# Fused layernorm, attention and gated FFN on eight cores: load order, wait distances and step numbers of the prologue

### What does this kernel compute?

```python
# x: (4, 2048, 4096); H = 32 heads of D = 128, 8 KV heads
xn = _layernorm(x, axis=-1)
# attention
q = _rope(xn @ wq + bq); k = _rope(xn @ wk + bk); v = xn @ wv + bv     # k, v repeated 4 times
scores = einsum('bqhd,bkhd->bhqk', q, k) / sqrt(D)
s = einsum('bhqk,bkhd->bqhd', softmax(scores), v)
# FFN with sparsemax-routed LoRA (E = 8 experts, rank R = 16)
base_out = einsum('bsd,od->bso', xn, W_base) + b_base
weights = sparsemax(einsum('bsd,ed->bse', xn, W_router) + b_router)
h = einsum('bsd,edr->bser', xn, lora_A)
g = silu(base_out + einsum('bser,bse,ero->bso', h, weights, lora_B))
return x + s * g
```

### What does the change do?

In phase one GpSimd issues x2 and the third block of value weights without waiting for x0. Then x3 and the fourth block follow when x0 has landed, with the other weights, x4 and x5 right behind. From x6 on each load waits for the tile three before it, where it was four before it up to x7 and five from x8 on. The second half of Q's first weights (`wtmp`) is issued as soon as the values are done, ahead of the centring of tile 13 and of both rope tables. VectorE copies the column sums of the low-rank weights after two of the four first tiles instead of after all four. The value product of the last tile waits for an earlier sum of squares. The three parts of the sparsemax go from steps 34, 42, 50 to 26, 30, 38, the transposes of its result from 60 to 50 and their copy from 61 to 53; ScalarE has an exp of one element at step 52. In the last head the four gate fills are spread over 55 steps instead of 52.

```diff
--- before.py
+++ after.py
@@ -63,7 +63,7 @@
             spread(list(range(f0, f0 + n)), list(range(base, base + 64)))
         else:
             for b in range(4):
-                spread([f0 + b], list(range(base + (0, 10, 24, 38)[b], base + (10, 24, 38, 52)[b])))
+                spread([f0 + b], list(range(base + (0, 10, 25, 40)[b], base + (10, 25, 40, 55)[b])))
         f0 += n
     return steps, done
 
@@ -301,11 +301,12 @@
                 wv_load(k)
                 if k == 0:
                     e.dma_start(out=c_id[:], in_=i128).then_inc(s_id, 16)
-                if k >= 1:
-                    e.wait_ge(s_x[k - 1], 16)
+                if k == 2:
+                    e.wait_ge(s_x[0], 16)
             e.dma_start(out=law3.rearrange("p fc c -> p (fc c)"), in_=law).then_inc(s_law, 16)
             for t in range(4, NT):
-                e.wait_ge(s_x[t - 4] if t < 8 else s_x[t - 5], 16)
+                if t >= 6:
+                    e.wait_ge(s_x[t - 3], 16)
                 if t == 15:
                     e.wait_ge(s_row, 4)
                     e.wait_ge(s_rw, 16 * 4)
@@ -320,11 +321,11 @@
             e.dma_start(out=wslot[0][:, 0:2048], in_=wblk[0][:, 0:2048]).then_inc(s_w[0], 16)
             e.dma_start(out=wslot[1][:, 0:2048], in_=wblk[0][:, 2048:4096]).then_inc(s_w[1], 16)
             e.dma_start(out=wslot[2][:, 0:2048], in_=wblk[1][:, 0:2048]).then_inc(s_w[2], 16)
+            e.wait_ge(s_v, NT)
+            e.dma_start(out=wtmp, in_=wblk[1][:, 2048:4096]).then_inc(s_w[3], 16)
+            e.dma_start(out=c_cos, in_=cosf).then_inc(s_cs, 16)
+            e.dma_start(out=c_sin, in_=ssin).then_inc(s_cs, 16)
             centre(NT - 3)
-            e.wait_ge(s_v, NT)
-            e.dma_start(out=c_cos, in_=cosf).then_inc(s_cs, 16)
-            e.dma_start(out=wtmp, in_=wblk[1][:, 2048:4096]).then_inc(s_w[3], 16)
-            e.dma_start(out=c_sin, in_=ssin).then_inc(s_cs, 16)
             centre(NT - 2)
             e.wait_ge(s_row, NT)
             e.dma_start(out=c_m32[:], in_=m32).then_inc(s_m32, 16)
@@ -514,13 +515,13 @@
             e.drain()
             e.wait_ge(s_bv, 16)
             for t in range(4):
+                if t == 2:
+                    e.wait_ge(s_csa, 1)
+                    e.tensor_copy(csa, bank[3][:, 0:138]).then_inc(s_csc, 1)
                 value_mean(t)
                 value_out(t)
-            e.wait_ge(s_csa, 1)
-            e.tensor_copy(csa, bank[3][:, 0:138]).then_inc(s_csc, 1)
-            e.drain()
-            token_mean(0)
-            token_mean(1)
+                if t >= 2:
+                    token_mean(t - 2)
             for t in (4, 5):
                 add_first(t)
                 add_second(t)
@@ -708,11 +709,11 @@
                 if st == 22:
                     e.wait_ge(s_cst, 64)
                     e.tensor_scalar(c_bh[:], c_bb[:], 0.5, None, ALU.mult).then_inc(s_bh, 1)
-                if st == 34:
+                if st == 26:
                     sparse_pairs()
-                if st == 42:
+                if st == 30:
                     sparse_mask()
-                if st == 50:
+                if st == 38:
                     sparse_end()
                 for r in ROPE_MU.get(st, ()):
                     scale_fill(ROPES[r])
@@ -851,7 +852,9 @@
                     e.wait_ge(s_rope, r + 1)
                     src = qch[(4 * h + b) % 4] if kind == "Q" else kt[h % 2][:, 512 * b:512 * b + 512]
                     e.activation(qsw, src, AF.Square, bias=0.0, scale=1.0).then_inc(s_sq, 1)
-                if st == 61:
+                if st == 52:
+                    e.activation(c_scr[:], c_eps[:], AF.Exp, bias=0.0, scale=1.0)
+                if st == 53:
                     for k in range(2):
                         e.wait_ge(s_htr, k + 1)
                         e.copy(hwT[:, 1024 * k:1024 * k + 1024], bank[3 + k].bitcast(BF16)).then_inc(s_hwT, 1)
@@ -865,7 +868,7 @@
                 if t in (4, 5):
                     e.wait_ge(s_vadd, t - 3)
                 elif t == NT - 1:
-                    e.wait_ge(s_acc, NT)
+                    e.wait_ge(s_op2, NT - 4)
                 elif t >= 6:
                     e.wait_ge(s_vadd, t - 1)
                 for fc in range(32):
@@ -1061,7 +1064,7 @@
                         e.wait_ge(s_vadd, NT)
                     e.matmul(bank[7][:, 0:16], c_m32[:], part[:, 16 * (r % 2):16 * (r % 2) + 16],
                              start=True, stop=True).then_inc(s_nrm, 1)
-                if st == 60:
+                if st == 50:
                     e.wait_ge(s_id, 16)
                     e.wait_ge(s_hw, 1)
                     for t in range(NT):
```

### What does the profiler show before the change?

The page is one execution under the profiler, slowest core; times in us unless marked ns, Lnnn a source line. Parts: engine busy times, 40 slices in busy tenths (PEclk is TensorE's granted clock), DMA queues, the critical chain, the costliest instruction groups (busy, mean ns, idle before and its releaser), DMA issues.

```text
span 1691.8 us, 36197 instructions; the slowest of 8 cores (1690.2 to 1691.8 us)
## 1 busy us (share of the span) xinstructions
PE 1643.7 (97%) x11608; PEld 919.2 (54%) x11608; DVE 733.5 (43%) x1954; ACT 963.4 (57%) x1493; POOL 239.3 (14%) x293
## 2 busy tenths in 40 slices
PE   4999979999999999999999999999999999999998
PEld 4856534555555555555555555555555555555555
DVE  3688555253543333434524242425424242424252
ACT  3465314655556666655566666554566666666667
POOL 1299741010000000000000000000101010101000
PEclk9999989999999999999999999999999999999999
DMA  9993244434433444435444443444343343343421
GB/s 144 168 169 54 44 70 86 85 84 76 79 84 82 80 84 81 83 72 96 76 88 83 81 85 80 82 91 68 76 85 80 85 80 85 80 85 79 85 73 48
DMA packets 88885, 143.82 MB, mean 85 GB/s; under 512 B 41584, under 2 KB 41600, under 8 KB 86016
## 3 DMA queue, kind: packets, MB, share of 16 engines
q0 software_dynamic: 13968, 61.50, 22.7%
q1 hardware_dynamic: 74736, 80.01, 21.7%
HBM read 177.79 MB, written 16.79 MB: 115 GB/s over the span
## 4 chain that ended last, share of the span: by engine, by line
PE 89%; DMA 4%; DVE 2%; DVEq 2%; issue 2%; ACT 1%; POOL 0%; ACTq 0%; POOLq 0%; SPq 0%
PE pb L1015 55%; PE pb L1032 14%; PE pb L1048 13%; PE pb L872 5%; DMA ar<-wvp 2%; PE pb L932 2%; DMA ar<-ssin 1%; PE pb L1018 1%; DMA xnt<-xt 1%; PE pb L884 0%; DVEq L503 0%; POOL xnt L296 0%; DVE ar L643 0%; DVEq L619 0%; PE pb L907 0%
## 5 line engine op out<-in xcount | busy, mean ns | idle before, releaser
L1015 PE MATMUL pb<-xnt,ar 128*128 128x512 bf16 x4608 | 1167.2, 380 | 9.0 <-DMA ar<-wblk 9.0
L827 ACT ACTIVATE ar<-pb,cneg 128x512 bf16<-128x512 f32 x1024 | 696.5, 686 | 534.0 <-PE pb L1048 526.2
L1015 PEld LDWEIGHTS pb<-xnt,ar 128*128 128x128 bf16 x4608 | 450.7, 98 | 449.1 <-issue 13.1
L1032 PEld LDWEIGHTS pb<-vt,ar 128*128 128x128 bf16 x4096 | 302.1, 98 | 204.3 <-issue 1.8
L1048 PE MATMUL pb<-ar 128*128 128x512 bf16 x1024 | 388.0, 379 | 2.0 <-ACT ar L827 2.0
L1032 PE MATMUL pb<-vt,ar 128*128 128x129 bf16 x4096 | 378.6, 220 | 0.6 <-ACT ar L827 0.4
L695 DVE TENSOR_TENSOR ar<-pb,ar 128x512 f32<-128x512 f32 x144 | 98.9, 687 | 156.4 <-PE pb L1015 84.9
L335 POOL TENSOR_TENSOR root<-bnd,c_half 128x1 f32<-128x1 f32 x64 | 36.4, 568 | 752.5 <-DVE bnd L662 752.5
L701 DVE SCALAR_TENSOR_TENSOR ar<-ar 128x512 bf16<-128x512 f32 x64 | 44.3, 692 | 189.1 <-ACT ar L848 166.2
L872 PE MATMUL pb<-ar,xnt 128*128 128x128 bf16 (+3 forms) x832 | 118.0, 304 | 2.2 <-DVE ar L460 1.9
L596 DVE RECIPROCAL rz<-pb 128x2 f32<-128x2 f32 x128 | 15.2, 160 | 240.8 <-PE pb L1032 238.0
(11 more groups left out here) (114 smaller groups left out, 803.2 us busy)
## 6 DMA issues: line engine op xcount, KB each, us to landing
ar<-rrow SPq DMA_DIRECT2D x144, 256.0 KB, 4.4
ar<-wblk POOLq DMA_DIRECT2D x56, 512.0 KB, 7.2
xnt<-xt POOLq DMA_DIRECT2D x16, 1024.0 KB, 26.4
ar<-xr SPq DMA_DIRECT2D x64, 256.0 KB, 3.1
out<-ar SPq DMA_DIRECT2D x64, 256.0 KB, 3.2
ar<-wblk POOLq DMA_DIRECT2D x16, 544.0 KB, 6.6
ar<-wvp POOLq DMA_DIRECT2D x4, 1024.0 KB, 30.9
ar<-law POOLq DMA_DIRECT2D x1, 1104.0 KB, 28.0
```

The costliest lines, as they stand in the source:

```text
L827: e.activation(exps[n % 4], bank[n % 3], AF.Exp, bias=cneg[:, u % 8:u % 8 + 1], scale=RSC).then_inc(s_exp, 1)
L1015: mm = e.matmul(ps[:].rearrange("p (t c) -> p t c", c=128), wj, xn4[:, 4 * b:4 * b + 4, j, :], start=j == 0, stop=kind != "G" and j == 31)
L1032: mm = e.matmul(bank[3 + k // 2][:, 256 * (k % 2):256 * (k % 2) + 129], exps[m % 4][:, 128 * k:128 * k + 128], vt4[:, i, u // 16, 0:129], ...
```

### What were the times without the change?

| | |
|---|---|
| median of 3 runs | 1695.4 us (1694.42 to 1695.48) |
| profiled execution | 1693.36 us, span of the slowest core 1691.8 us |
| spans and mean granted clock of the cores | 1690.2 to 1691.8 us, 0.993 to 0.996 |
| busy: PE, PEld | 1643.7 us (97%), 919.2 us (54%) |
| busy: ACT, DVE, POOL | 963.4 us (57%), 733.5 us (43%), 239.3 us (14%) |
| PE in 0:20, 20:40, 40:60, 60:80 us | 1.39, 16.73, 17.39, 19.11 us busy |
| PE in 200:220, 220:240, 260:280 us | 11.41, 17.31, 17.64 us busy; granted clock 0.88, 0.86, 1.00 |
| DMA share in 20 to 140 us | 0.97 to 1.04, 162 to 177 GB/s |
| POOL in 80 to 180 us | 19.96 to 20.00 us busy in each 20 us |

### Did it help?

The kernel now needs 0.75% more time.

The kernel after took 1707.87 us (median of 4 runs, 1706.78 to 1708.68) against 1694.91 us for the kernel before on the same chip: 13.0 us slower, ratio 1.0075, 95% interval 1.0062 to 1.0087. In some executions of any of these kernels the cores of one die or both run at a lower clock and take longer; every time given here is the median of the others. The span of the slowest core is 1705.2 us, and the cores lie between 1701.5 and 1705.2 us with granted clocks of 0.989 to 0.991.

The account below looks back on a forecast made before the run. It took transfers to set the head, and TensorE, busy back to back after the first 280 us, the rest. A remaining 1 to 2 us of the hoisted load plus about 1 of small terms gave 1695.4 - 3 = 1692.4 us, range 1684 to 1699.

Parts of the forecast that it names:

- the head gains next to nothing: At the start, transfers limit and TensorE waits 13.4 us for x; earlier issue would gain 0 to 1 us.
- the earlier means of the tokens: Small term in the first 280 us: token means ready sooner, 0.9 us, within about 1 us of small gains.
- the delay of the centrings: On GpSimd, x9 would wait for x6, from 75.30 to about 88 us, moving weight loads from 190.53 to about 202.
- a shift passes whole to the end: After the first 280 us TensorE is busy back to back, so any shift of attention's start reaches the end whole.
- costs TensorE about 5 us near tile 8: Row copies also wait for the later centrings, which would cost TensorE about 5 us near tile 8.
- My sentence on the slower side: If later centrings also held ACT's squares and VectorE's sums, weights would land near 225: about 1700 us; slower, chance 0.18.
- the hoisted load is the real gain: Early issue of Q's second half could remove TensorE's 9.0 us stall at 211.6 us; 1 to 2 us would remain.
- The timing of the loads: Six 0.5 MB loads behind 202, 3.3 to 3.8 us each: Q's second half at 218 to 220, last table 224 to 227.
- The small terms: Exp's table load off the path, earlier token means (0.9) and the gates (0.3): about 1 us more gain together.
- The exp's table load: Small term: the table load of exp goes off the path, part of about 1 us of small gains.
- The 0.3 us of the gates: Small term: a small move of the last gate fills would gain 0.3 us.

### Why was the prediction wrong?

I forecast 1692.4 us, 3 us faster, within 1684 to 1699. The kernel took 1707.87 us, 13.0 us slower than before.

**The main cause of the outcome** is one wait. From x8 on, the load of tile t of x waits for tile t-3 where it waited for t-5 (for x6 and x7 it was t-4). GpSimd works in program order, so the wait ahead of x9's load also holds the first centring, the subtraction of the mean from tile 0, which started at 90.07 us instead of 76.95. With the old waits put back and all else of the change kept, the kernel took 1691.53 us, where the kernel before took 1693.78; with the new waits alone in the kernel before, 1708.56 us. With a distance of four tiles from x8 on the centrings started at 83.56 us and the kernel took 1699.85 us; with the distance of three, but each centring ahead of the wait, they started at 83.03 us and it took 1700.11 us; the kernel before took 1693.11 beside these two. The last two differ in how many loads are in flight and agree in time, so it is the start of the centrings that counts.

**Right: the head gains next to nothing.** I said that x tiles land in order of issue and that earlier issue only makes the queue longer. Tile 4 of x was issued at 14.42 us instead of 40.37 and had landed by 75.60, where it had by 75.30. TensorE's wait for x was 13.8 us where it was 13.4, and tile 4's values began 2.0 us earlier; I had given the head up to 1 us and the earlier means of the tokens 0.9.

**Right: the delay of the centrings, and that a shift passes whole to the end.** I put x9's issue at about 88 us and the first weight loads at about 202; they came at 89.53 and 203.68. The first scores of attention began 14.0 us late and the span was 13.4 us longer.

**Wrong, the first step that failed: "costs TensorE about 5 us near tile 8".** The stall was 14.2 us. The forecast named one path only, that ScalarE's copies of rows wait for centrings to free a buffer. But such a copy sits in ScalarE's program order ahead of squares of tile 9 and of the diagonal matrices of tile 7, for which TensorE waits. In the trace the centring of tile 4 ends at 134.39 us, the diagonals are done 6.7 us later, and TensorE, ready since 127.16 us, goes on at 141.31. The kernel before had only little slack there: ScalarE's row copy already waited for GpSimd three times between 100 and 140 us, 7.3 us in all, and TensorE did not feel it. Nearly the whole 13.1 us of delay therefore became TensorE's delay, and the first fill began 13.2 us late. My sentence on the slower side came near this coupling (weights landing near 225 us, 1700 us in all). Q's second half did land at 225, and the time was still 8 us above that; the rest is the next step.

**Wrong, the second step that failed: "the hoisted load is the real gain".** Of the 9 us that the early issue of Q's second half could give, the forecast let 1 to 2 remain. TensorE's wait for Q's second half did go from 9.0 to 0.3 us. But I took transfers to be all that the rope chain waits for. VectorE's rope copies and products are held while GpSimd centres: a copy of 0.29 us took 8.92 us and ended at 240.29, when the last centring ended at 240.1. So TensorE ran on for one more fill and then waited 11.3 us, until 244.29, for the partial norm (partial sums for the bound of the softmax) that comes of the same chain. In the kernel before, the last centring ended at 228.6 us, the rope got through at 228.7 and TensorE had its norm at 233.03. With centrings cut short, the way from the first copy to the norm took 4.6 us (216.80 to 221.39). From that I estimate that without the hold the norm would have come at 234.9 us here, 1.9 us later than before, so 9.4 of the 11.3 us are the hold.

Two runs show this hold as the cause. With Q's second half and the rope tables issued early and nothing else changed, the kernel took 1692.93 us against 1693.78, not to be told from no change: the 9.0 us wait for weights came back as an 11.5 us wait for the norm. The same kernel with the last three centrings cut to 4 of 128 tokens took 1682.90 us, 10.0 us less. The gain of the early issue exists, and GpSimd's centrings hide it.

The Trainium skill, page "SBUF — State Buffer", section "Who interferes with whom", says that VectorE and GpSimd share one pair of ports as an exclusive lock, taken by VectorE's copies in two-port modes and by its operations with two inputs in SBUF against a GpSimd operation that reads there, and that whoever issues first has the pair for the whole instruction while the other fully blocks. The traces agree on which operations are held (no row names the mode of the copies): a copy for 8.92 us and a product of two operands for 9.00 us, while an addition of VectorE's with one operand in PSUM ran at its usual 0.69 us during a centring (at 224.06 us). They differ on the rest, and here the measurement decides. The hold lasted through four of GpSimd's instructions, and the held copy has its start at 231.37 us, 0.37 us ahead of the first of them (231.74), so by these starts, which are rough on GpSimd, it was not the later one that was blocked.

**The timing of the loads was short.** I priced six loads at 3.3 to 3.8 us each behind 202 us, which makes 221.8 to 224.8 for the last and not the 224 to 227 that I wrote. Measured from the first issue at 203.68, the last of the six landed at 229.83, 4.4 us each. Q's second half, which I expected at 218 to 220 us, was there at 225.05; it was not issued with the others but at 207.17, when TensorE, late itself, was done with the values.

**The small terms.** The exp's table load of 1.28 us left the path: TensorE's wait of 0.8 us behind it is gone. So is the 0.9 us wait for the means of the tokens. One gain stood at nothing in the forecast: TensorE's 1.9 us wait ahead of the last tile's value product is absent in every run in which that product waits for an earlier sum of squares, and there in the two of the kernel before with other parts of the change alone. The 0.3 us of the gates were not measured by themselves.

**The sum as it came out:** TensorE was 13.2 us late at the first fill. Of this 8.7 us were regained when Q's second half was there at once (225.05 against 220.63 is 4.4 late). The fill that follows ran in 7.93 us instead of 10.35, and then the held rope made TensorE 11.3 us late at the first norm (244.29 against 233.03). The next fill took 9.28 us instead of 7.07 and later waits 0.8 us more, which makes the 14.0 us at the first scores.

### What carries over to other kernels?

A wait on a queue that also does arithmetic delays everything behind it in program order: before a prefetch distance is shortened, list what stands behind the wait and how much slack its consumers have, along every engine's own order and not only along the semaphore. When a wait for a transfer is removed, ask what else the same consumer needs at that moment, and look in the trace for instructions far over the usual time of their group, since these show a hidden holder that the list of waits does not name. A run in which the suspected holder does next to nothing tells in one step how much is hidden.

### What did the runs show of the hardware?

A VectorE operation that meets GpSimd's in-place centring can be held far longer than one of GpSimd's instructions of 2.1 us: through four of them back to back (8.92 and 9.00 us against 8.39 us of centring). It can get through in the half microsecond in which GpSimd issues a transfer (with Q's second half and the tables issued early, a copy ended at 218.43 us in such a gap at 218.23). It can also get through between two centring instructions: in the same run a copy ended at 216.28 us after 1.14 us, where one centring instruction followed another (216.09) with no transfer between them. No run shows what decides this. All eight cores of all seven kernels with full centrings have a copy or product held for 1.9 us or more in this stretch, and no core of the kernel with short centrings has one.

TensorE also loses time at a lower granted clock after a stall. After the stalls of 14.2 and 11.3 us the clock was 0.73 in 120 to 140 us and 0.78 in 240 to 260 us, a mean over stretches at 1.2 and at 2.4 GHz; the fill right after the second stall took 9.28 us instead of 7.07, and the token product after the first 3.84 us instead of 2.14. The kernel before had 1.00 in these two stretches but 0.86 in 220 to 240 us: it paid in the same way for its 9.0 us stall, behind which 36 matmuls took 10.35 us where they took 7.93 in the kernel after. So the lower clock behind the second stall adds about nothing to the difference between the two kernels, and that behind the first adds 1.7 us.
